# Reordering the steps of all four engines in a four-layer graph network kernel

**Profile.** How to read it: one execution, slowest core, us unless ns; L and a number is a source line. 1 busy time by engine, 2 the same in 40 slices (tenths; PEclk the granted TensorE clock), 3 DMA queues, 4 the chain that set the end, 5 groups by cost and what they waited for, 6 DMA issues and landing times.

```text
span 246.0 us, 5689 instructions; the slowest of 8 cores (243.9 to 246.0 us)
## 1 busy us (share of the span) xinstructions
PE 233.2 (95%) x1689; PEld 160.1 (65%) x1689; DVE 215.4 (88%) x734; ACT 202.8 (82%) x546; POOL 128.7 (52%) x149
## 2 busy tenths in 40 slices
PE   7699868999999999999999999999999999999993
PEld 3597346885879697797698575565465555645571
DVE  2366999999999999899997889799979899788995
ACT  4538999999999999999996786988869876966870
POOL 4145499578699888753746557262111502063063
PEclk9859999999999999999999999999999999999999
DMA  4895000000000000000000000000000000000014
GB/s 133 210 235 143 3 0 3 1 1 4 0 4 0 3 3 0 0 3 1 4 0 3 0 1 3 0 3 1 0 3 1 3 0 0 3 0 1 3 43 129
DMA packets 9951, 5.82 MB, mean 24 GB/s; under 512 B 321, under 2 KB 9793, under 8 KB 9922
## 3 DMA queue, kind: packets, MB, share of 16 engines
q1 hardware_dynamic: 7794, 4.42, 7.1%
q10 hardware_dynamic: 2128, 1.05, 1.5%
HBM read 4.42 MB, written 1.05 MB: 22 GB/s over the span
## 4 chain that ended last, share of the span: by engine, by line
PE 82%; DVE 8%; ACT 4%; issue 3%; POOL 1%; DVEq 0%; ACTq 0%; POOLq 0%
PE banks L512 14%; PE banks L514 14%; PE banks L513 14%; PE banks L656 12%; PE banks L645 5%; PE banks L764 3%; PE banks L751 3%; PE banks L524 2%; DVE logit L1328 2%; PE banks L624 2%; PE banks L698 2%; PE banks L533 1%; PE banks L709 1%; PE banks L544 1%; PE banks L588 1%
## 5 line engine op out<-in xcount | busy, mean ns | idle before, releaser
L919 ACT ACTIVATE prob<-prob,negmax 128x128 f32<-128x128 f32 x128 | 49.8, 405 | 0.1
L1134 POOL TENSOR_TENSOR prob<-prob,rowinv 128x512 f32<-128x512 f32 x30 | 34.0, 1152 | 10.2 <-DVE rowinv L1352 10.0
L656 PE MATMUL banks<-u_t,probT 128*128 128x128 f32 x256 | 31.3, 277 | 0.0
L656 PEld LDWEIGHTS banks<-u_t,probT 128*128 128x128 f32 x256 | 30.1, 192 | 1.3 <-DVE probT L1358 0.2
L1328 DVE CUSTOM_DVE_ANT_0 logit<-banks,l_mask_t 128x128 f32<-128x128 f32 x128 | 28.0, 284 | 1.0 <-PE banks L624 1.0
L1182 POOL TENSOR_TENSOR hs_lo<-hs,hs_hi 128x512 f16<-128x512 f32 x10 | 12.5, 1251 | 30.0 <-DVE hs_hi L1506 12.0
L919 ACT ACTIVATION_READ_ACCUMULATOR prob<-prob,negmax 128x1 f32 x128 | 26.1, 204 | 0.0
L512 PE MATMUL banks<-agg_hi_t,wih_hi 128*128 128x512 f16 (+1 forms) x63 | 23.2, 369 | 0.4 <-DVE agg_lo_t L1445 0.4
L512 PE MATMUL banks<-hs_hi,whh_hi 128*128 128x512 f16 (+1 forms) x63 | 23.2, 369 | 0.1
L514 PE MATMUL banks<-hs_hi,whh_lo 128*128 128x512 f16 (+1 forms) x63 | 23.2, 369 | 0.0
L514 PE MATMUL banks<-agg_hi_t,wih_lo 128*128 128x512 f16 (+1 forms) x63 | 23.2, 369 | 0.0
(11 more groups left out here) (215 smaller groups left out, 676.2 us busy)
## 6 DMA issues: line engine op xcount, KB each, us to landing
xw<-in_x SPq DMA_DIRECT2D x4, 256.0 KB, 7.0
adj_in<-in_adj SPq DMA_DIRECT2D x4, 256.0 KB, 7.5
out<-xw ACTq DMA_DIRECT2D x3, 256.0 KB, 2.4
weight_sb<-in_weight SPq DMA_DIRECT2D x1, 589.5 KB, 8.0
fc_sb<-in_fc SPq DMA_DIRECT2D x2, 256.0 KB, 6.0
fc_sb<-in_fc SPq DMA_DIRECT2D x1, 512.0 KB, 8.0
gru_sb<-in_gru SPq DMA_DIRECT2D x1, 512.0 KB, 9.8
out<-xw ACTq DMA_DIRECT2D x2, 128.0 KB, 2.3
```

Source lines behind the costliest of these rows:

```text
L656: last = mm(bank_of(st)[:, 0:D], probT[:, b % RPT, cols(h)], u_t[:, b % RU, cols(h)], start=(h == 0), stop=(h == HEADS - 1))
L919: a.activation(prob[:, b % RP, cols(h)], prob[:, b % RP, cols(h)], ACT.Exp, scale=sign, bias=negmax[:, b % RP, h:h + 1], accum_out=rowsum[ ...
L1134: p.tensor_tensor(four(prob[:, b % RP, c]), four(prob[:, b % RP, c]), rowinv[:, b % RP, 4 * half:4 * half + 4].unsqueeze(2) .broadcast_to( ...
```

**Old kernel.**

| | before |
|---|---|
| time, median of 3 runs | 248.61 us (248.24 to 248.68) |
| the profiled execution's own time | 248.04 us |
| span of its slowest core | 246.0 us (cores: 243.9 to 246.0) |
| TensorE matmul busy | 233.2 us (95%) |
| VectorE, ScalarE, GpSimd busy | 215.4, 202.8, 128.7 us |
| granted TensorE clock, 12 to 17 us | 0.50 of full speed, 1.00 in nearly all of the rest |

**Computes.**

```python
h = jnp.maximum(_layernorm(x, axis=-1), 0.0)
x = x + _L0_gnn_ref(h, adj, ...)   # 8-head attention: logits = q + k^T, mask, leaky_relu, softmax,
                                   #   attn @ feat_proj, @ fp_w + fp_b + feats, sigmoid
h = jnp.maximum(_layernorm(x, axis=-1), 0.0)
x = x + _L1_gnn_ref(h, adj, ...)   # 1-head attention: leaky_relu(src + dst), mask, softmax, @ (h @ W)
h = jnp.maximum(_layernorm(x, axis=-1), 0.0)
x = x + _L2_gnn_ref(h, adj, ...)   # ((1 + eps) * h + adj @ h) @ W1 + b1, relu, @ W2 + b2
h = jnp.maximum(_layernorm(x, axis=-1), 0.0)
x = x + _L3_gnn_ref(h, adj, nodemask, ...)   # 5 steps of a gated recurrent unit on A^T (h @ weight[l])
```

**Change tried.** The same steps are done with the same operations, in other orders and in part in other PSUM banks. Some elementwise steps move from one engine to another, and four constants are signalled by the semaphore `zeroed` in place of one of their own. Of the orders, the beginning and the end and the steps that change engines are shown.

```diff
     "tensor": """
-        PH:0@0 PH:1@1 PH:2@0 HT:0,0@1 PB@0 PQ@2 PG:0@3 PG:1@4 KQ:0@2 PO@5 U:0@4,2 S:0@0,1 HT:0,1@3 PS@4 S:1@6,7 PW:0@2
-        PW:1@5 PW:2@0 U:1@1,6 U:2@7,1 S:2@6,7 S:3@2,3 KQ:1@4 ADJ:0@6 HT:0,2@7 U:3@2,3 PW:3@1 PT:0@6,4 KQ:2@7 S:4@5,6
+        PH:0@0 PH:1@1 PH:2@0 PB@1 HT:0,0@0 PQ@2 PG:0@1 PG:1@3 KQ:0@0 PO@2 U:0@3,0 S:0@4,5 PS@2 HT:0,1@1 S:1@6,7 PW:0@0
+        PW:1@3 PW:2@4 U:1@5,6 U:2@7,0 S:2@5,6 S:3@1,2 KQ:1@7 ADJ:0@5 U:3@1,2 HT:0,2@6 PW:3@0 PT:0@7,6 KQ:2@7 S:4@5,6
...
-        GU:14@3 GH:15@6 GR:15@4 GU:15@2 GI:15@3 GR:16@6 GI:16@7 T:17@3 GH:16@6 GH:17@2 AG:17@4 XT:0@3 GU:16@6 GU:17@7
-        T:18@6 GR:17@4 AG:18@5 GI:17@6 T:19@4 GH:18@0 GR:18@2 AG:19@1 GU:18@7 GI:18@6 AG:20@1 GH:19@0 GR:19@7 GR:20@6
-        GH:20@1 GI:19@7 GI:20@2 GU:19@6 GU:20@3 XT:1@2 PH:3@7 XT:2@3 XT:3@2 XT:4@7
+        GU:14@7 GR:15@6 GI:15@7 GH:15@2 GU:15@1 GR:16@3 XT:0@2 GI:16@7 T:17@6 GH:16@3 GH:17@1 AG:17@0 GU:16@6 GU:17@7
+        T:18@6 GR:17@0 AG:18@3 GI:17@6 T:19@0 GH:18@4 GR:18@1 AG:19@0 GU:18@3 GI:18@1 AG:20@2 GR:19@4 GR:20@0 GH:19@1
+        GH:20@5 GI:19@4 GI:20@0 GU:19@1 GU:20@4 XT:1@0 XT:2@5 XT:3@4 XT:4@0 PH:3@1
     "scalar": """
-        PX PF PK:0 LA:0,0 PQ HT:0,0 PG:0 PG:1 PB KQ:0 PL:0 LA:0,1 PO U:0,0 U:0,1 PL:1 HT:0,1 LA:0,2 LK:0 PW:0 PW:1
-        U:1,0 U:1,1 PS PW:2 U:2,0 E:0 E:1 KQ:1 HT:0,2 E:2 PW:3 LK:3 KQ:2 E:3 U:3,0 PT:2,0 PT:2,1 E:4 LK:5 PW:4 E:5
+        PK:0 LA:0,0 PX PF PB PQ HT:0,0 PG:0 PG:1 KQ:0 LA:0,1 PO PL:0 U:0,1 PL:1 HT:0,1 LA:0,2 LK:0 PW:0 U:1,0 U:1,1
+        PW:1 PW:2 PS U:2,0 E:0 E:1 KQ:1 HT:0,2 E:2 PW:3 LK:3 KQ:2 E:3 U:3,0 PT:2,0 PT:2,1 E:4 PW:4 LK:5 E:5 X1:0 U:4,0
...
-        GU:16 T:18 GR:17 AG:18 T:19 GU:17 GN:17 AG:19 GR:18 GU:18 AG:20 XT:0 GN:18 GR:19 GR:20 GN:19 GN:20 GU:19 GU:20
-        XT:1 XT:2 XT:3 XT:4
+        AG:18 T:19 GU:17 GN:17 AG:19 GR:18 GU:18 AG:20 GN:18 GR:19 GR:20 GN:19 GN:20 GU:19 GU:20 XT:0 XT:1 XT:2 XT:3
+        XT:4
     "vector": """
-        LN:0,0 AL:0 AM:0 PK:1 LN:0,1 HT:0,0 PQ LN:0,2 PG:0 PG:1 KQ:0 KB:0,0 KB:0,1 S:0 S:1 PE PW:0 LN:0,3 SM:0 SM:1 PS
-        LK:1 HT:0,1 S:2 S:3 E:0 SM:2 SM:3 LK:2 U:2,1 ADJ:0 KQ:1 E:1 HT:0,2 PW:1 PT:0,0 PW:2 PT:0,1 E:2 PW:3 S:4 O:0
+        LN:0,0 AL:0 PK:1 LN:0,1 PQ AM:0 HT:0,0 LN:0,2 PG:0 PG:1 KQ:0 KB:0,0 KB:0,1 U:0,0 S:0 S:1 SM:0 PE SM:1 PW:0
+        LK:1 LN:0,3 HT:0,1 PS S:2 S:3 LK:2 SM:2 SM:3 U:2,1 E:0 E:1 KQ:1 PL:1 HT:0,2 PT:0,0 ADJ:0 PT:0,1 PW:1 E:2 PW:2
...
-                            pool.memset(tile[:, :], value).then_inc(consts_set.sem, 1)
-                        pool.memset(half_col[:, :], 0.5).then_inc(consts_set.sem, 1)
+                            pool.memset(tile[:, :], value).then_inc(zeroed.sem, 1)
+                        pool.memset(half_col[:, :], 0.5).then_inc(zeroed.sem, 1)
...
-                            pool.wait_ge(*consts_set.at(3))
+                            pool.wait_ge(*zeroed.at(9))
```

More of the change, by code:

```diff
@@ L111 @@
     "tensor": """
-        PH:0@0 PH:1@1 PH:2@0 HT:0,0@1 PB@0 PQ@2 PG:0@3 PG:1@4 KQ:0@2 PO@5 U:0@4,2 S:0@0,1 HT:0,1@3 PS@4 S:1@6,7 PW:0@2
-        PW:1@5 PW:2@0 U:1@1,6 U:2@7,1 S:2@6,7 S:3@2,3 KQ:1@4 ADJ:0@6 HT:0,2@7 U:3@2,3 PW:3@1 PT:0@6,4 KQ:2@7 S:4@5,6
-        O:0@0 PT:1@1,4 S:5@5,6 PT:2@0,1 O:1@4 PW:4@2 S:6@0,1 PT:3@5,4 ADJ:1@6 ADJ:2@7 O:2@5 ADJ:3@0 O:3@1 U:4@4,1
-        U:5@5,0 S:7@6,7 PT:4@2,4 PT:5@5,1 U:6@3,2 S:8@4,5 U:7@6,2 HT:0,3@7 HT:1,0@0 O:4@1 O:5@4 V1:0@0 D1:0@3 PT:6@2,0
-        S:9@4,5 S:10@6,7 KQ:3@3 U:8@1,0 O:6@2 PT:7@4,5 S:11@6,7 PT1:0@2 O:7@4 O1:0@5 U:9@2,3 PT:8@6,5 S:12@0,1
@@ L117 @@
[L117 to L126, removed]
@@ new lines @@
+        O:0@3 PT:1@0,6 S:5@4,5 PT:2@3,0 O:1@6 S:6@0,1 PW:4@3 PT:3@6,4 ADJ:1@5 O:2@7 ADJ:2@6 ADJ:3@0 O:3@2 S:7@4,5
+        U:4@3,2 U:5@0,3 PT:4@2,1 PT:5@0,7 U:6@6,2 S:8@0,1 U:7@3,7 HT:0,3@2 HT:1,0@4 O:4@5 O:5@0 V1:0@4 D1:0@6 PT:6@5,4
+        S:9@2,3 S:10@0,1 KQ:3@6 U:8@7,4 O:6@5 PT:7@2,3 S:11@0,1 PT1:0@5 O:7@2 O1:0@5 U:9@3,4 PT:8@0,5 S:12@6,7
+        U:10@3,2 U:11@4,0 O:8@5 PT:9@1,2 PT:10@5,6 O:9@1 S:13@6,7 S:14@2,3 O:10@5 Z:0@4 U:12@1,5 PT:11@6,7 U:13@0,6
+        O:11@7 H:0@4,7 HT:1,1@2 U:14@3,4 Y:0@7 D1:1@2 V1:1@6 PT:12@3,2 PT:13@7,6 S:15@4,5 HT:1,2@2 O:12@7 PT1:1@6
@@ new lines @@
+        U:15@3,4 HT3:0@5 O1:1@6 D1:2@2 V1:2@5 AG:0@6 O:13@7 GH:0@0 GR:0@6 GU:0@2 PT:14@6,7 GI:0@3 Z:1@0 PT:15@6,1
+        PT1:2@3 O:14@7 O1:2@0 H:1@1,6 O:15@4 T:1@5 Y:1@7 AG:1@6 GH:1@5 GR:1@4 Z:2@6 HT:1,3@7 GU:1@4 GI:1@5 D1:3@7
+        H:2@6,5 HT3:1@7 V1:3@6 Y:2@5 PT1:3@4 AG:2@1 O1:3@4 GR:2@0 T:3@1 GI:2@4 GH:2@6 GH:3@7 AG:3@5 GU:2@6 GR:3@0
+        Z:3@1 GU:3@4 H:3@6,7 GI:3@5 HT3:2@6 Y:3@7 T:4@5 GH:4@6 AG:4@7 AG:5@5 GH:5@4 GR:4@1 GR:5@5 GI:4@4 HT3:3@1
+        GU:4@0 AG:6@5 GI:5@4 GU:5@1 T:7@4 GR:6@5 GH:6@1 GH:7@4 AG:7@0 GI:6@6 GU:6@7 T:8@1 GU:7@6 GH:8@7 AG:8@0 GR:7@1
@@ new lines @@
+        GR:8@5 T:9@1 T:10@0 GI:7@4 GI:8@5 GH:9@1 AG:9@4 GU:8@5 AG:10@0 GR:9@7 GU:9@6 GI:9@7 GR:10@0 GH:10@7 T:11@6
+        GI:10@1 GH:11@0 AG:11@7 GU:10@6 GU:11@1 GR:11@6 T:12@1 T:13@7 GI:11@5 GH:12@6 AG:12@1 GH:13@0 AG:13@7 GR:12@5
+        GI:12@1 GU:12@4 GU:13@5 GI:13@1 T:14@6 GR:13@4 AG:14@7 GH:14@6 T:15@4 T:16@3 GR:14@2 AG:15@0 GI:14@1 AG:16@3
+        GU:14@7 GR:15@6 GI:15@7 GH:15@2 GU:15@1 GR:16@3 XT:0@2 GI:16@7 T:17@6 GH:16@3 GH:17@1 AG:17@0 GU:16@6 GU:17@7
+        T:18@6 GR:17@0 AG:18@3 GI:17@6 T:19@0 GH:18@4 GR:18@1 AG:19@0 GU:18@3 GI:18@1 AG:20@2 GR:19@4 GR:20@0 GH:19@1
@@ L130 @@
+        GH:20@5 GI:19@4 GI:20@0 GU:19@1 GU:20@4 XT:1@0 XT:2@5 XT:3@4 XT:4@0 PH:3@1
     """,
     "scalar": """
-        PX PF PK:0 LA:0,0 PQ HT:0,0 PG:0 PG:1 PB KQ:0 PL:0 LA:0,1 PO U:0,0 U:0,1 PL:1 HT:0,1 LA:0,2 LK:0 PW:0 PW:1
-        U:1,0 U:1,1 PS PW:2 U:2,0 E:0 E:1 KQ:1 HT:0,2 E:2 PW:3 LK:3 KQ:2 E:3 U:3,0 PT:2,0 PT:2,1 E:4 LK:5 PW:4 E:5
-        X1:0 LK:6 U:4,0 LA:0,3 PT:4,0 PT:4,1 PT:5,0 PT:5,1 U:6,1 E:6 HT:1,0 HT:0,3 E:7 V1:0 E:8 PT:6,0 KQ:3 E1:0 LK:9
-        PT:7,0 PT:7,1 LK:10 PT1:0 E:9 E:10 X1:1 LK:11 U:10,1 E:11 LK:12 LA:2,0 E:12 LK:13 Z:0 E:13 X1:2 H:0 U:12,0
@@ L136 @@
[L136 to L140, removed]
@@ L141 @@
-        GU:9 GN:9 GR:10 T:11 GN:10 AG:11 GU:10 GU:11 GR:11 T:12 T:13 AG:12 GN:11 AG:13 GR:12 HI:11 GN:12 GU:12 T:14
-        GU:13 GR:13 AG:14 T:15 T:16 GN:13 GR:14 AG:15 AG:16 GN:14 GU:14 GR:15 GU:15 HI:14 GN:15 GR:16 T:17 AG:17 GN:16
-        GU:16 T:18 GR:17 AG:18 T:19 GU:17 GN:17 AG:19 GR:18 GU:18 AG:20 XT:0 GN:18 GR:19 GR:20 GN:19 GN:20 GU:19 GU:20
-        XT:1 XT:2 XT:3 XT:4
+        PK:0 LA:0,0 PX PF PB PQ HT:0,0 PG:0 PG:1 KQ:0 LA:0,1 PO PL:0 U:0,1 PL:1 HT:0,1 LA:0,2 LK:0 PW:0 U:1,0 U:1,1
@@ new lines @@
+        PW:1 PW:2 PS U:2,0 E:0 E:1 KQ:1 HT:0,2 E:2 PW:3 LK:3 KQ:2 E:3 U:3,0 PT:2,0 PT:2,1 E:4 PW:4 LK:5 E:5 X1:0 U:4,0
+        LK:6 LA:0,3 PT:4,0 PT:4,1 PT:5,0 U:5,1 U:6,1 E:6 HT:0,3 HT:1,0 E:7 V1:0 E:8 PT:6,0 KQ:3 E1:0 LK:9 PT:7,0
+        PT:7,1 LK:10 PT1:0 E:9 E:10 X1:1 LK:11 U:10,1 E:11 LK:12 LA:2,0 E:12 LK:13 Z:0 E:13 X1:2 H:0 PL:2 HT:1,1 LK:14
+        U:12,0 U:12,1 U:13,1 U:14,0 V1:1 PT:12,0 PT:12,1 PT:13,0 E1:1 PT:13,1 HT:1,2 LK:15 PT1:1 N:0 HT3:0 E:14 AG:0
+        E:15 GR:0 LA:2,1 E1:2 Z:1 GU:0 GN:0 PT1:2 V1:2 PT:15,1 U:15,1 HI:0 H:1 X1:3 T:1 AG:1 LA:2,2 GR:1 GH:1 Z:2
@@ new lines @@
+        HT:1,3 GU:1 GN:1 H:2 N:1 E1:3 HT3:1 V1:3 PT1:3 AG:2 T:3 GH:2 GR:2 AG:3 LA:2,3 GN:2 GU:2 Z:3 GR:3 GH:3 H:3 HI:2
+        HT3:2 N:2 GN:3 I:2 T:4 GU:3 AG:4 AG:5 GH:4 GH:5 GR:4 N:3 GR:5 HI:3 HT3:3 I:3 AG:6 GN:4 GU:4 GN:5 GU:5 T:7 GR:6
+        AG:7 GN:6 GU:6 T:8 HI:4 AG:8 GR:7 GR:8 T:9 T:10 GN:7 GN:8 AG:9 GU:7 GU:8 AG:10 GR:9 HI:7 HI:8 GU:9 GN:9 GR:10
+        T:11 AG:11 GN:10 GU:10 GU:11 GR:11 T:12 T:13 AG:12 GN:11 AG:13 GR:12 HI:11 GN:12 GU:12 T:14 GR:13 AG:14 GU:13
+        T:15 T:16 GN:13 GR:14 AG:15 GU:14 GN:14 AG:16 GR:15 GU:15 GN:15 GR:16 T:17 HI:15 AG:17 GN:16 GU:16 T:18 GR:17
@@ L145 @@
+        AG:18 T:19 GU:17 GN:17 AG:19 GR:18 GU:18 AG:20 GN:18 GR:19 GR:20 GN:19 GN:20 GU:19 GU:20 XT:0 XT:1 XT:2 XT:3
+        XT:4
     """,
     "gpsimd": """
-        PC LN:0,0 LN:0,1 LN:0,2 XB:0 XB:1 LN:0,3 PL:0 PL:1 AM:1 NM:0,0 NM:0,1 KB:1,0 KB:1,1 NM:1,0 NM:1,1 NM:2,0
-        NM:2,1 NM:3,0 NM:3,1 KB:2,0 AM:2 NM:4,0 NM:4,1 KB:2,1 NM:5,0 NM:5,1 LN:1,0 LA:1,0 NM:6,0 NM:6,1 XB:2 AM:3
-        NM:7,0 NM:7,1 AL:1 NM:8,0 NM:8,1 KB:3,0 KB:3,1 XL:0 NM:9,0 NM:9,1 NM:10,0 NM:10,1 LN:2,0 XB:3 NM:11,0 NM:11,1
@@ L150 @@
-        LN:1,1 LA:1,1 NM:12,1 NM:13,0 NM:13,1 LN:1,2 LA:1,2 LN:3,0 J:0 PL:2 LN:2,1 NM:14,0 NM:14,1 NM:15,1 XL:1 LO:0
-        LN:2,2 LN:1,3 LN:3,1 LA:3,1 DF:1 LO:1 XL:2 LN:2,3 LN:3,2 XL:3 LO:2 J:2 LN:3,3 J:3 LO:5 LO:6 HW:8 LO:7 ZD:9
-        HW:11 ZD:13 HW:13 HW:14 HW:15 LO:15 ZD:17 HW:17 ZD:18 ZD:20 HW:19 HW:20
+        PC LN:0,0 LN:0,1 LN:0,2 XB:0 XB:1 LN:0,3 AM:1 NM:0,0 NM:0,1 KB:1,0 KB:1,1 NM:1,0 NM:1,1 NM:2,0 NM:2,1 NM:3,0
+        NM:3,1 KB:2,0 AM:2 NM:4,0 KB:2,1 PL:0 NM:4,1 NM:5,0 NM:5,1 LN:1,0 LA:1,0 NM:6,0 NM:6,1 XB:2 AM:3 NM:7,0 NM:7,1
@@ L153 @@
+        AL:1 NM:8,0 NM:8,1 KB:3,0 KB:3,1 XL:0 NM:9,0 NM:9,1 NM:10,0 NM:10,1 LN:2,0 XB:3 NM:11,0 NM:11,1 LN:1,1 LA:1,1
```

(23 more changed lines are left out.)

**Estimate beforehand.** TensorE was called the long engine, with VectorE and ScalarE setting the pace from 30 to 60 us. Gains of 0.4 + 0.2 + 0.2 less 0.1 made 0.7 us, so 247.9 us, between 246.4 and 249.4.

**After the run.** Slower: a run takes 2.3% more time than it did.

The changed kernel is slower: 254.5 us median against 248.43, ratio 1.0234 with a 95% interval of 1.0183 to 1.0284. The median takes in one disturbed run of 284.98 us that the ratio leaves out; the other three took 253.1, 253.1 and 255.9 us. The profiled execution took 253.1 us, with a span of 251.0 us on its slowest core. I had forecast 247.9 us, between 246.4 and 249.4.

What follows compares the result with a forecast made beforehand.

Steps and rivals of the forecast that it cites:

- VectorE and ScalarE pace the stage from 30 to 60 us: Stretch from 30 to 60 us: VectorE busy 29.65 and ScalarE 29.85 of 30 us set the pace; TensorE, 26.97, waits.
- Opening worth 0, or 0.1 us lost: Opening: normalisation ends about 0.4 us earlier, but bias fills keep TensorE's restart near 9.4 to 9.5 us; 0 or 0.1 lost.
- ScalarE's stream 0.54 us earlier for an eviction given to VectorE, 0.4 us kept: Start of attention: half the first value product's eviction fills VectorE's 0.96 us gap, moving ScalarE 0.54 us forward; 0.4 kept.
- The weight split costs 0.4 us on VectorE: Attention stage: VectorE, already full, takes over a weight split, estimated at about 0.4 us.
- 0.2 us back in the recurrent layers and 0.2 at the end: Recurrent layers: 0.2 us from TensorE waits; end: another bank for the third store's transposes, which waited 0.73 us, at most 0.2.
- The rival, 249.5 us: Attention stage: VectorE, not ScalarE, paces, so added 0.4 + 0.5 us is paid in full; no own chance, slower overall 0.22.

**Why the prediction was wrong.**

The forecast was 0.7 us faster; the change made the kernel about 2.3% slower. The main cause: in the new order, steps of VectorE that take their data from SBUF are issued while GpSimd is at work on steps of its own, and VectorE stands still until GpSimd lets it in. The largest is the residual step of the first group: 2.75 us in place of 0.64, because another step was put between it and the reciprocal that sets GpSimd going. With that step alone put ahead of the reciprocal, the changed kernel took 251.08 us in place of the 253.1 us of its profiled execution. In the kernel before, where a mere exchange of two neighbours lets GpSimd start first, the step took 2.38 us and the kernel 249.55 us, against 248.1. A weight split moved from GpSimd to VectorE is the second: 1.14 us, of which about 0.4 us is work. With it put back on GpSimd, the stretch from the second group's keys to the last transposes, which had grown by 4.9 us, shrank by 0.9 us. Together the two account for 2.6 us of the 4.9; the other 2.3 us are open.

- **VectorE and ScalarE pace the stage from 30 to 60 us.** Right for VectorE, which is busy 29.41 of 30 us there, while TensorE does 24.75 us in place of 26.97; ScalarE has fallen from 29.85 to 28.49. But the prediction took VectorE's busy time for work. In such a row a step that is held counts as busy, and of the 5.5 us that VectorE's busy time grew, the excess of three steps is 4.2.
- **Opening worth 0, or 0.1 us lost.** Right: on the slowest core TensorE restarts at 9.35 us in place of 9.41, and reaches the first value product at 21.41 in place of 21.44.
- **ScalarE's stream 0.54 us earlier for an eviction given to VectorE, 0.4 us kept.** Wrong. The half eviction did fit VectorE's gap, but ScalarE's other half had to wait 0.35 us for TensorE, and a weight eviction of 0.30 us that stood ahead of the second group's normalisation now stands behind it. The first exponentials start at 29.90 us in place of 29.61. In a kernel with the long steps moved out of GpSimd's way, this and a later half eviction were both put back on ScalarE: the attention stage, from the second group's keys to the last graph's transposes, took the same 94.4 us, and so did the 10.2 us ahead of it.
- **The weight split costs 0.4 us on VectorE.** The term was mis-sized: 1.14 us. A subtraction of the same 128x256 size elsewhere on VectorE, with one input in PSUM, takes 0.42 us, with GpSimd at work or not; so about 0.7 us, an estimate, is holding.
- **The residual step was not in the sum at all.** This is the step of the prediction that failed most: the exchange of the reciprocal with its neighbour was in the changed order, and it was passed over as one of many moves that change no work. It was worth 2.1 us on VectorE and 1.7 us of the stretch.
- **0.2 us back in the recurrent layers and 0.2 at the end.** Wrong: the changed kernel is 4.6 us behind at the second and at the nineteenth aggregation step of the recurrent layers, and 4.9 us at the last transposes. The transposes that had waited 0.73 us wait 1.43 us. The prediction put that wait down to a bank, with the late state besides; it ended with the state: in both kernels the transposes start 0.06 us after the GpSimd step that finishes their state (241.55 and 246.31 us). The wait is longer because the matmuls on zeros, which stood ahead of the transposes before them, were moved to the very end.
- **The rival, 249.5 us, VectorE paying for 0.9 us of added work.** Right in direction and in engine, wrong in cause and size: the two half evictions, put back, gave nothing in the attention stage, and of the weight split's 1.14 us more was holding than work.

The Trainium skill, on the page "SBUF — State Buffer", section "Who interferes with whom", says that a VectorE instruction with two inputs in SBUF and a GpSimd instruction that reads SBUF exclude each other, and that the one issued first has the port while the other waits it out. The traces agree in who waits: the residual step reads two SBUF tensors, and is 0.64 us long when issued 0.16 us ahead of GpSimd's step, 2.75 us when issued behind it; half evictions of the first attention's value products from PSUM took 0.63 to 0.69 us on VectorE, with GpSimd at work or not. They differ in how long: the residual step waited out three GpSimd instructions and not one.

Of the 4.9 us, 2.3 us remain when the residual step is put ahead of the reciprocal, the weight split back on GpSimd and a recurrent bias step, held for 1.0 us, to where GpSimd is idle. 1.9 us remain when also a reciprocal that releases GpSimd is put behind a leaky step, and the two half evictions back on ScalarE. Where these 1.9 us arise is read from traces only. That last kernel is 0.4 us behind at the third group's keys, 0.9 us at the transposes of graph 13's probabilities and 2.0 us at those of graph 15, and keeps about that to the end; so more than half comes between those two graphs. There the transposes for the recurrent layers wait 0.52 us for a normalisation on VectorE that the new order puts behind a mask step and two softmax steps (and this kernel behind the bias step too), a gating step on VectorE is held for 0.7 us, and the transposes of graph 14 wait 0.34 us for GpSimd's normalising. Curing the bias step's hold gave nothing, since the leaky step was held instead, and curing that one gave nothing either, since GpSimd then began its steps 1.8 us later. How the 1.9 us divide among order, banks and holds was not separated.

**What to carry to other kernels.**

Before two neighbours on VectorE are exchanged, look at what each releases on GpSimd: in this kernel a step that reads two SBUF tensors belonged ahead of, or directly behind, the step that sets GpSimd going, and not one place later. A busy VectorE is not necessarily working; compare the length of single steps of the same shape, and look at GpSimd's rows beside each one that is long. Where holds come in a row, curing one may only move the collision to the next, so count the gain at the end of the stage and not in the step.

**What the hardware showed beyond this.**

- The residual step was not let in between GpSimd's back-to-back steps: issued at 57.76 us, it ended 0.55 us after the last of three at 59.95, two step boundaries later, and in the exchanged kernel before it also passed one boundary by. The leaky step, issued at 120.15 us, ended at 121.59; GpSimd's two steps took 2.48 us beside it in place of 2.04, so it came in between them. What decides between the two cases was not tried.
- A step of two elements with one tensor input was held as well: 1.15 us in place of 0.17, until GpSimd's step beside it ended.
